# Six of eight chunks normalised inside the last attention steps, eight slots for the token weights, and another queue for the first maxima

## What was changed

- The second stack's pieces are issued right after part 4 has gone to DRAM, ahead of part 5; the two stores of the first maxima move from SP's queue, ahead of the pieces, to ACT's.
- Chunks 0 to 5 (24 tiles) are normalised by DVE alone in the last steps of attention; chunks 6 and 7 stay in the routing loop, shared between ACT and DVE. Their transposes, and the last projections, are reordered to fit.
- The inverse standard deviation no longer comes from ACT's Sqrt and DVE's reciprocal with a Newton step of five operations, but from a power of -0.5 on POOL and a Newton step of three. It is taken in six parts (24, 4, 4, 16, 8 and 8 columns) instead of four (28, 4, 16, 16).
- `cw_t` has a slot for each of the eight chunks instead of two, so no copy and no store waits for an earlier store.
- ACT runs one Silu on a single column and the first two roundings of the experts' weights inside the routing loop, after the last Sigmoid.
- PE's wait for the last `cw_t` copy moves from before the first up product to before the first down product.

The core of the diff:

```diff
-        cw_t = sb("cw_t", [64, 2, 512])
+        cw_t = sb("cw_t", [64, N_CHUNK, 512])
...
+        EARLY = 6
...
# SP
-            for j in (4, 5):
-                late_part_out(j)
-            sp.wait_ge(st_free, b_entry["max", 0] + 1)
-            max_rows_in(0)
+            late_part_out(4)
             for x in range(LOADS):
                 load_piece(1, x)
+            late_part_out(5)
...
-                if c % 4:
-                    sp.wait_ge(cw_out[c // 4], 16 * (c % 4))
-                sp.dma_start(cw_dram[:, 512 * c:512 * c + 512], cw_t[:, c % 2, :]).then_inc(cw_out[c // 4], 16)
+                sp.dma_start(cw_dram[:, 512 * c:512 * c + 512], cw_t[:, c, :]).then_inc(cw_out[c // 4], 16)
...
# PE
-            for c in pr_of_step(NSTEP):
-                project_chunk(c)
-            pe.wait_ge(u_taken, NJ)
-            pe.wait_ge(a_free, A_ENTRIES)
...
             for c in range(N_CHUNK + 4):
                 if c < N_CHUNK:
-                    pe.wait_ge(normed_a, c + 1)
                     pe.wait_ge(normed_d, c + 1)
+                    if c >= EARLY:
+                        pe.wait_ge(normed_a, c - EARLY + 1)
+                    if c < 2:
+                        pe.wait_ge(st_free, B_ENTRIES)
...
+                if c == 0:
+                    for n in pr_of_step(NSTEP):
+                        project_chunk(n)
...
-                if c == 2:
-                    project_out(N_CHUNK - 1, ring_u[:, 1, :], [pr_full])
+                if c == 4:
+
+                    project_out(N_CHUNK - 1, ring_a[:, 1, 0:512], [pr_full])
...
-            pe.wait_ge(cwt_sb, N_CHUNK)
-
+
+            pe.wait_ge(xt_lo, N_CHUNK)
+            pe.wait_ge(aff_taken, N_CHUNK)
+            pe.wait_ge(sig_done, N_CHUNK)
...
                 pe.wait_ge(lo_done, v + 1)
+                if v == 0:
+                    pe.wait_ge(cwt_sb, N_CHUNK)
...
# ACT
             take_max(0)
+
+            act.wait_ge(st_free, b_entry["max", 0] + 1)
+            for r in range(2):
+                act.dma_start(stack[64 * r + ROWS_A:64 * r + ROWS_B, 0, q_at(0, 0, 0):q_at(0, 0, 0) + 2048],
+                              max_rows[:, 0, :]).then_inc(max_in, 16)
...
-            std_dev(0, slice(0, NT - 4))
...
+                if n == N_CHUNK - 1:
+
+                    nc.scalar.activation(warm[:, :], ident32[:, 0:1], ACT.Silu)
+                    round_parts(0)
+                    round_parts(1)
                 n = c - 4
                 if n >= 0:
                     act.wait_ge(cwt_full, n + 1)
-                    if n >= 2:
-                        act.wait_ge(cw_out[(n - 2) // 4], 16 * ((n - 2) % 4 + 1))
-                    nc.scalar.copy(cw_t[:, n % 2, :], ring_a[0:E, n % 2, 0:512]).then_inc(cwt_sb, 1)
+                    nc.scalar.copy(cw_t[:, n, :], ring_a[0:E, n % 2, 0:512]).then_inc(cwt_sb, 1)
...
-                if q == 10:
-                    std_dev(2, slice(0, 16))
...
-            std_dev(3, slice(16, 32))
-            act.wait_ge(rstd_done, 4)
             for c in range(4, 8):
+                act.wait_ge(rstd_done, 5 if c < 6 else 6)
                 norm(c)
...
# DVE
+            def inverse_std(n, ts):
+
+                nc.vector.tensor_scalar(var_eps[:, ts], mean_var[:, ts, 1], EPS, None, ALU.add).then_inc(var_ready, 1)
+                dve.wait_ge(root_done, n + 1)
+                link(nc.vector.scalar_tensor_tensor(newton[:, ts], var_eps[:, ts], -0.5, rstd0[:, ts], ALU.mult, ALU.mult))
+                link(nc.vector.tensor_tensor(newton2[:, ts], newton[:, ts], rstd0[:, ts], ALU.mult))
+                link(nc.vector.scalar_tensor_tensor(rstd[:, ts], newton2[:, ts], 1.5, rstd0[:, ts], ALU.add, ALU.mult))
+                nc.vector.scalar_tensor_tensor(shift[:, ts], mean_var[:, ts, 0], -1.0, rstd[:, ts], ALU.mult, ALU.mult
+                                               ).then_inc(rstd_done, 1)
+                dve.wait_ge(rstd_done, n + 1)
...
                 elif NSTEP - 12 <= s < NSTEP - 6:
                     moments(s - (NSTEP - 12))
+                elif s == NSTEP - 6:
+                    dve.wait_ge(dve_chain, steps[0])
+                    inverse_std(0, slice(0, 4 * EARLY))
+                elif s >= NSTEP - 3:
+                    for c in range(2 * (s - NSTEP + 3), 2 * (s - NSTEP + 3) + 2):
+                        normalise_tiles(range(4 * c, 4 * c + 4))
...
-            inverse_std(0, slice(0, NT - 4))
-            dve.wait_ge(pv_done, NSTEP)
-            normalise(0)
             for c in range(N_CHUNK + 2):
-                if c + 1 < N_CHUNK:
-                    normalise(c + 1)
+
+                if EARLY <= c + 1 < N_CHUNK:
+                    normalise_tiles(range(4 * c + 6, 4 * c + 8))
...
                 if c == 0:
                     invert_sums(NJ - 1)
-                if c == 2:
+                    for n in pr_of_step(NSTEP):
+                        take_projection(n)
+                    dve.wait_ge(a_free, A_ENTRIES)
+                    link(statistics(N_CHUNK - 2))
+                    link(aggregate(N_CHUNK - 2))
+                    inverse_std(1, slice(4 * EARLY, 4 * EARLY + 4))
+                if c == 4:
                     dve.wait_ge(pr_full, 1)
-                    add_rows(N_CHUNK - 1, ring_u[:, 1, :]).then_inc(pr_taken, 1)
+                    add_rows(N_CHUNK - 1, ring_a[:, 1, 0:512]).then_inc(pr_taken, 1)
                     dve.wait_ge(pr_taken, 1)
                     link(statistics(N_CHUNK - 1))
                     link(aggregate(N_CHUNK - 1))
-                    inverse_std(1, slice(NT - 4, NT))
+                    inverse_std(2, slice(NT - 4, NT))
...
-                elif q == 10:
-                    variance(slice(0, 16))
                 elif q == 12:
-                    newton_step(2, slice(0, 16))
+                    inverse_std(3, slice(0, 16))
...
-            inverse_std(3, slice(16, 32))
+                if c % 2:
+                    inverse_std(4 + (c - 5) // 2, slice(4 * c - 4, 4 * c + 4))
...
# POOL
+            def inverse_root(n, ts):
+                if n == 0:
+                    pool.wait_ge(halves_set, 1)
+                pool.wait_ge(var_ready, n + 1)
+                nc.gpsimd.tensor_tensor(rstd0[:, ts], var_eps[:, ts], minus_half[:, ts], ALU.pow).then_inc(root_done, 1)
...
+                if s == NSTEP - 5:
+                    inverse_root(0, slice(0, 4 * EARLY))
...
+            inverse_root(1, slice(4 * EARLY, 4 * EARLY + 4))
             normalise_att(N_CHUNK - 1)
 
             for c in range(N_CHUNK):
+                if c == 2:
+                    inverse_root(2, slice(NT - 4, NT))
                 pool.wait_ge(sel_done, c + 1)
...
+            for n, ts in ((3, slice(0, 16)), (4, slice(16, 24)), (5, slice(24, 32))):
+                inverse_root(n, ts)
```

More of the change, by code:

```diff
@@ L120, in build @@
         var_eps = sb("var_eps", [128, NT])
-        std = sb("std", [128, NT])
+        minus_half = sb("minus_half", [128, NT])
+        warm = sb("warm", [128, 1])
         rstd0 = sb("rstd0", [128, NT])
@@ L244, in build @@
         var_ready = sem("var_ready")
-        std_ready = sem("std_ready")
+        root_done = sem("root_done")
+        halves_set = sem("halves_set")
         rstd_done = sem("rstd_done")
@@ L341, in build @@
                     b_entry["max", max_of_step(s)] = len(b_entry)
+        B_ENTRIES = len(b_entry)
         def st_done(s, i):
@@ L648, in _ @@
             for c in range(N_CHUNK):
-                sp.wait_ge(normed_a, N_CHUNK + c + 1)
+                sp.wait_ge(normed_a, N_CHUNK - EARLY + c + 1)
                 sp.wait_ge(normed_d, N_CHUNK + c + 1)
@@ L849, in _ @@
                         pe.wait_ge(cent_split, 2)
+                        pe.wait_ge(a_free, A_ENTRIES)
                     pe.wait_ge(xt_lo, n + 1)
@@ L862, in _ @@
                     if n == 1:
-                        pe.wait_ge(pr_taken, 1)
+                        pe.wait_ge(u_taken, NJ)
                     if n >= 2:
@@ L872, in _ @@
                     pe.wait_ge(cw_done, n + 1)
+                    if n == 1:
+                        pe.wait_ge(pr_taken, 1)
                     if n >= 2:
@@ L1019, in _, with round_parts @@
             take_u(NJ - 1)
-            def std_dev(n, tiles):
-                act.wait_ge(var_ready, n + 1)
-                nc.scalar.activation(std[:, tiles], var_eps[:, tiles], ACT.Sqrt).then_inc(std_ready, 1)
-            std_dev(0, slice(0, NT - 4))
+            def round_parts(n):
+                act.wait_ge(w_ld[n % 3], 16 * (n // 3 + 1))
+                if n >= 3:
+                    act.wait_ge(dn_done, 4 * (n - 2))
+                nc.scalar.copy(w_two[:, n % 3, :], w_in[:, n % 3, :]).then_inc(w_two_full, 1)
             def norm(c):
@@ L1033, in norm @@
                 last.then_inc(normed_a, 1)
-            act.wait_ge(rstd_done, 1)
-            norm(0)
             for c in range(N_CHUNK + 4):
-                if c + 1 < N_CHUNK:
-                    if c + 1 == N_CHUNK - 1:
```

(40 more changed lines are left out.)

## What the kernel has to compute

```python
x = layernorm(x + attention(x))              # (x - mean) / sqrt(var + 1e-5)
shared = silu(xf @ Ws_up) @ Ws_down
aff = xf @ centroids.T
_, idx = top_k(aff + expert_biases, 8)
w = sigmoid(take_along_axis(aff, idx)); w = w / (sum(w) + 1e-8)
cw = zeros((T, E)).at[arange(T)[:, None], idx].add(w)
h = silu(einsum('td,edf->etf', xf, W_up))
y = einsum('etf,efd->etd', h, W_down)
x = layernorm(x + shared + einsum('etd,te->td', y, cw))
```

## Baseline

| | before |
|---|---|
| time, median of 3 | 1187.06 us (1185.49 to 1187.47) |
| profiled execution | 1185.41 us, span 1183.6 us |
| busy PE / DVE / ACT / POOL | 1088.5 / 1036.9 / 952.8 / 295.2 us |
| mean granted clock of TensorE, share of full | 0.959 |

### One profiled run, no edit

One profiled execution on the slowest core, in us unless ns is written; L12 is line 12 of the kernel. 1 busy time (PEld: TensorE's weight loads), 2 busy tenths in 40 slices (PEclk: granted clock), 3 DMA queues, 4 the chain that ended last, 5 costly groups with the idle time before them and its releaser, 6 DMA issues. The chain is left out here.

```text
span 1183.6 us, 22930 instructions
## 1 busy us (share of the span) xinstructions
PE 1088.5 (92%) x7560; PEld 556.1 (47%) x7560; DVE 1036.9 (88%) x1996; ACT 952.8 (80%) x1799; POOL 295.2 (25%) x445
## 2 busy tenths in 40 slices
PE   6579999999999999999999985599999997999994
PEld 3223333333333333333333324367777775777773
DVE  3679999999999999999999935779999988999997
ACT  6448888888888888888888884488888887888885
POOL 3512444643344344434443231100000000000000
PEclk9759999999999999999999996799999999999998
DMA  6753444443434343434341001346666654666662
GB/s 173 230 135 92 122 138 134 119 116 101 122 106 117 101 119 106 124 98 122 105 120 40 30 20 41 134 156 229 229 223 222 226 183 149 233 231 231 223 218 59
DMA packets 89122, 167.99 MB, mean 142 GB/s; under 512 B 21028, under 2 KB 52772, under 8 KB 80292
## 3 DMA queue, kind: packets, MB, share of 16 engines
q1 hardware_dynamic: 88140, 165.73, 45.0%
q10 hardware_dynamic: 864, 0.79, 0.2%
HBM read 138.95 MB, written 26.74 MB: 140 GB/s over the span
## 5 line engine op out<-in xcount | busy, mean ns | idle before, releaser
L1163 DVE CUSTOM_DVE_ANT_0 junk<-ring_a,corr_add_sb 128x1024 bf16<-128x1024 f32 x512 | 601.8, 1218 | 42.1 <-PE ring_a L720 31.5
L1015 ACT ACTIVATE probs<-banks 128x512 f32<-128x512 f32 x1024 | 537.5, 603 | 96.4 <-PE banks L750 96.0
L750 PE MATMUL banks<-stack 60*128 60x128 bf16 (+3 forms) x1792 | 316.2, 291 | 6.3 <-ACT probs L1015 4.9
L1441 POOL TENSOR_TENSOR probs<-probs,corr_mul_sb 128x256 f32<-128x256 f32 x256 | 187.2, 731 | 393.5 <-ACT probs L1015 393.0
L766 PE MATMUL banks<-probs,v_stage 128*32 128x512 f32 x2048 | 274.5, 608 | 2.5
L750 PEld LDWEIGHTS banks<-stack 60*128 60x128 bf16 x1792 | 129.4, 94 | 284.2 <-ACT probs L1015 254.9
L707 PE MATMUL ring_a<-stack 58*128 58x512 bf16 x512 | 201.1, 394 | 18.5 <-DVE row_max L1163 12.2
L893 PE MATMUL banks<-x_hi,w_two 128*128 128x512 f32 x528 | 209.7, 398 | 7.3 <-ACT w_two L1094 7.3
L720 PE MATMUL ring_a<-stack 58*128 58x128 bf16 (+2 forms) x1280 | 203.2, 256 | 0.0
L1325 DVE TENSOR_TENSOR hid_w<-cb,hid 128x512 f32<-128x512 f32 x256 | 177.3, 693 | 27.6 <-ACT hid L1075 2.9
L1075 ACT ACTIVATE hid<-banks 128x512 f32<-128x512 f32 x264 | 157.7, 597 | 39.3 <-PE banks L893 39.3
(11 more groups left out here) (100 smaller groups left out, 598.2 us busy)
## 6 DMA issues: line engine op xcount, KB each, us to landing
cb<-cw_dram SPq DMA_DIRECT2D x64, 1024.0 KB, 5.0
part_raw<-w_dram SPq DMA_DIRECT2D x66, 256.0 KB, 5.1
stack<-k_dram SPq DMA_DIRECT2D x94, 96.0 KB
stack<-k_dram SPq DMA_DIRECT2D x31, 288.0 KB
w_dram<-part_raw SPq DMA_DIRECT2D x33, 256.0 KB, 3.6
u_dram<-part_raw SPq DMA_DIRECT2D x32, 256.0 KB, 3.1
stack<-q_dram SPq DMA_DIRECT2D x30, 192.0 KB
stack<-q_dram SPq DMA_DIRECT2D x90, 64.0 KB
```

The costliest lines, as they stand in the source:

```text
L750: last = nc.tensor.matmul(banks[:, entry % 3, 128 * lo:128 * lo + width], stack[64 * kh:64 * kh + ROWS_B, n % 3, kc:kc + 128], stack[64 * ...
L1015: nc.scalar.activation(probs[:, s % NP_SLOTS, i, :], banks[:, b_entry["st", s, i] % 3, :], ACT.Exp).then_inc(st_free, 1)
L1163: nc.vector.tensor_tensor_reduce(out=junk[:, entry % 2, :], in0=ring_a[:, entry % 2, :], in1=corr_add[:, h, 896 - 128 * qt:896 - 128 * qt ...
L1441: nc.gpsimd.tensor_tensor(blk, blk, mul, ALU.mult).then_inc(diag_done, 1)
```

## Forecast, written ahead of the run

Three serial stages: attention bound by VectorE's row maxima, routing a chain from first normalisation to token weights, experts bound by TensorE. 4 + 13.5 + 1 - 1 = 17.5 us off 1187.06 gives 1169.5 us, range 1163 to 1177.

## On the chip

The edit saved 0.83% of the run time.

| | before | after |
|---|---|---|
| time, median | 1186.28 us (1184.23 to 1187.47, 4 runs) | 1175.73 us (1175.58 to 1177.73, 4 runs) |
| ratio, 95% interval | | 0.9917, 0.9898 to 0.9935 |
| span of the profiled execution | 1183.6 us | 1173.8 us |

The kernel became 0.8% faster, about 10 us, where 17.5 had been forecast. Five moments cut both executions into stages; each is a start in the timeline, in us, and the last column is the change of the stage that ends there.

The account below looks back on a forecast made before the run.

Parts of the forecast that it names:

- The routing term: From first normalisation to first expert product: earlier transposes and selections, no store waits, earlier rounding and table load; 13.5 us saved.
- The part with the slots: Routing: with eight slots copies no longer wait 9.09 us for a store; first expert product moves from 770.67 to about 757.
- The part with the normalisations: Routing: VectorE loses most normalisations between selections, about 0.9 us each.
- The first selection no longer comes behind the last projection: Routing: first selection (733.07) freed from that wait; together with first transposes at about 712 instead of 718.37, 6 to 9 us.
- The start: Attention start: second stack's pieces, issued some 10 us earlier, land before needed, ending TensorE's 4.69 us stand; 4 us saved.
- 1 or 2 us back: Attention start: loss allowed because maxima share the DMA engines with the pieces and part 5 goes out later.
- The experts: Expert stage: two table loads leave ScalarE in the middle, but TensorE is the bound; about 1 us saved.
- The end: After the experts: split inverse adds about 2 us of VectorE, ScalarE's 3.18 us is halved; about 1 us lost.
- the 10 us that the forecast feared: GpSimd's power: some 10 us each, three on the path holding VectorE 30 us, kernel near 1200 us; slower given 0.03.

## Review

### Why the prediction was right in direction and too large

**Main cause.** The kernel gained 9.8 us by the profiled spans because the routing stage became 12.6 us shorter, from the last copy of the attention product to the first Silu of the experts (60.25 us before, 47.68 after; another execution of the same routing code took 57.95 us, so 10 to 13 us). The inverse deviation by a power on GpSimd, split in two at the end, gave 3.4 us back there, and the experts 1.2. The stage up to that copy was 1.8 us shorter, less than the 2.8 us by which two executions of the same start differed.

**The routing term, 13.5 us forecast, was right in size (12.6 measured) and half wrong in its reasons, so that it came out near is in part luck.**
- The part with the slots held: the copies would no longer wait 9.09 us for a store, and the product would follow the last choice sooner. From the end of the last choice to the first Silu it took 10.79 us before, 4.77 with the eight slots alone in the kernel before, and 3.12 after; the last 1.65 us go with the roundings and the table load, moved into the loop, whose two rows were 1.14 and 1.28 us, and with the first products, which no longer wait for the last copy. The wait for the stores is not the same each time: with two slots, another execution took 9.06 us where the first took 10.79. By the times, the eight slots alone gave 3.3 us (1.3 to 5.3).
- The part with the normalisations, "about 0.9 us each" off VectorE for most choices, had the price right and the count wrong. Before, four of the seven steps from one choice to the next held a normalisation and took 4.2 us each; two of these still hold one, and the first of the other two fell to 3.37 us. With the early normalisation alone undone the first Silu came 48.9 us after the copy, only 1.2 us later than in the changed kernel.
- "The first selection no longer comes behind the last projection" was true and worth nothing: with that projection put back ahead of it, the first choice started 3.7 us later and the last ended no later (44.1 us after the copy, 44.6 in the changed kernel), since the block costs VectorE its 4.1 us (730.56 to 734.68 us) wherever it stands.
- What the forecast did not price by itself carried the rest, about 3.7 us: the inverse deviation of six chunks exists before the last step, so the first transposition does not wait for the projection, its statistics, Sqrt and Newton step, and VectorE comes to the reciprocal of the last sums 4.3 us after the copy instead of 8.6. In the kernel before, the last projection waited for that reciprocal, VectorE 3.54 us for the projection, and the first choice came behind both. This is read from the timelines and reached by exclusion; it was not undone by itself.

**The start, 4 us forecast, was the step that failed first.** The forecast allowed "1 or 2 us back" for the maxima that share the DMA engines with the pieces. TensorE's stand of 4.69 us for the second stack's pieces did go, but the first maxima were there only 9.4 us after their issue, and TensorE stood 5.28 us for them. With this part alone in the kernel before the ratio was 0.9990 (0.9977 to 1.0002). In the profiled executions the attention ended 1.84 us earlier, and two executions of the same start differ by 2.8 us. The Trainium skill says in "DMA: Bandwidth & Descriptors", section "Issuing engines are not separate DMA queues", that transfers started by different engines run on the same 16 DMA engines and interleave; the trace agrees in that the stores of part 5, issued beside the maxima on SP's queue, were as slow as the 16 KB on ScalarE's (up to 8.8 us, and 9.4). No run kept the maxima on SP's queue behind the pieces, so what the move of the queue did by itself stays open.

**The experts, 1 us saved by the forecast, lost 1.2 us.** Two table loads of 1.28 us each left ScalarE, as said, but VectorE, which before went on with other units between the variance and the Newton step, now stands there for 3.01 us until 16 columns of the power are done:

```profile
976.47 0.18 DVE L1216 SCALAR_TENSOR_TENSOR newton<-var_eps,rstd 128x16 f32<-128x16 f32 x1 [3.01 <-POOL rstd L1404]
```

Units 140 to 152 lost 0.66 us by it; 0.3 us went in the first units. These twelve units took 25.73 us in each of the four profiled executions with Sqrt in the middle, and 26.39 to 27.10 us in the four with the power. With Sqrt put back the 0.66 us came back at that place, but the experts as a whole took 395.33 us against 395.49, so the rest of this loss is not explained.

**The end, 1 us lost by the forecast, lost 3.4 us.** The forecast added busy time: one inverse more, ScalarE's half done earlier. It missed what sets the end: the four stores start once the first of the chunks is whole, and VectorE, in program order, normalises no chunk before the second inverse. Two inverses, each 2.73 us (1158.16 to 1160.89 us for the first), stand where one of 1.79 us stood, and the first store came 3.42 us later. With Sqrt in one piece it came 3.43 us sooner again, and the kernel took 1172.72 us. How much of this is the power and how much the split was not separated by a run. An estimate from rows: the inverse of 16 columns by one power held VectorE for 4.0 us in the middle (973.29 to 977.31 us), 2.2 us more than Sqrt's 1.79, and two of 2.73 us take 1.5 us more than that.

**The sum.** 4 + 13.5 + 1 - 1 = 17.5 us forecast; 1.8 + 12.6 - 1.2 - 3.4 = 9.8 us measured, in one execution of each kernel. Of the missing 7.7 us, 2.2 are the start, 0.9 routing, 2.2 the experts, 2.4 the end.

### What to carry to other kernels

A wait that is taken away shows its worth only with the next wait behind it: the pieces' early loads removed 4.69 us and made 5.28 us for 16 KB of maxima, so put a small transfer that the next step needs ahead of the bulk, not beside it; in the kernel before, where the maxima went ahead, the first scores ran 3.9 us after their issue. When several things move at once, undo them one by one: here the most visible part, normalising early, was worth about 1 us, and a larger buffer with two deleted waits about 3 to 6 us by itself. Before a difference of 2 us in one stage is believed, look at the same stage in a second execution with the same code: here such stages differed by up to 2.8 us. An engine that waits in program order for a helper should be given other work between question and answer, above all at the end, where the first store should not stand behind the last piece's arithmetic.

### What the hardware showed that was not expected

The power on GpSimd is neither free nor the 10 us that the forecast feared, and its time grows with the columns. Timeline of the first one and of what VectorE did behind it:

```profile
699.24 4.18 POOL L1404 TENSOR_TENSOR rstd<-var_eps,minus_half 128x24 f32<-128x24 f32 x1
703.39 1.41 POOL L1445 TENSOR_TENSOR probs<-probs,corr_mul_sb 128x256 f32<-128x256 f32 x2
703.45 0.70 DVE L1216 SCALAR_TENSOR_TENSOR newton<-var_eps,rstd 128x24 f32<-128x24 f32 x1 [14.69 <-POOL rstd L1404]
704.18 0.65 DVE L1217 TENSOR_TENSOR newton<-newton,rstd 128x24 f32<-128x24 f32 x1
704.87 0.18 DVE L1218 SCALAR_TENSOR_TENSOR rstd<-newton,rstd 128x24 f32<-128x24 f32 x1
```

Its rows are 1.01 us for 4 columns, 1.64 for 8, 2.90 for 16 and 4.18 for 24, which is about 0.16 us per column and 0.4 us besides; VectorE's own waits (1.13, 1.75 and 3.01 us for 4, 8 and 16) bear them out. Sqrt on ScalarE took 0.21 us for 16 columns.

The rows also show two small VectorE instructions of 0.70 and 0.65 us, each lasting until one of GpSimd's two multiplications ended, and the next of the same size 0.18 us. The Trainium skill says in "SBUF — State Buffer", section "Who interferes with whom", that a VectorE instruction with two SBUF inputs contends with a GpSimd instruction that reads SBUF; these rows agree.
